# Feed-forward: first layer taken from x without its scale, scaled per token behind the product

### What does this kernel compute?

```python
def ffn(x, ...):                                   # called on layernorm(x), before and after the attention
    global_context = x.mean(axis=1, keepdims=True)   # mean over the 512 tokens
    gf = _global_net(global_context, ...)            # 128 -> 64 -> 32 -> 1: gelu, gelu, sigmoid
    out = x
    for _ in range(3):
        tf = _coupling_net(out, ...)                 # 128 -> 128 -> 64 -> 32 -> 1: three gelus, sigmoid
        combined = 0.7 * gf + 0.3 * tf
        coupling = 0.1 + adaptive_range * (combined - 0.5) * 2.0
        out = out + coupling * _twist(out)           # _twist swaps and signs the four quarters of the 128 features
    return out

x = x + 0.5 * ffn(layernorm(x))
x = x + attention(layernorm(x))                      # 16 heads of 8
x = x + 0.5 * ffn(layernorm(x))
```

### Which lines change?

In the first feed-forward ScalarE subtracts the mean and turns the sign (`xc` = mean - x), and TensorE transposes `xc`; in the second TensorE transposes `x` itself, and the first layer's weights (`w1`, `w1t`, `g1`) are centred on the chip in between (`center_weights`), which takes the mean out. The products are taken token by token, VectorE scales each by the token's inverse deviation (`take_z`, `take_u`), and the scaled first product is transposed for the gelu, which adds the bias in every cycle. The token sum becomes a product of the rows with the inverse deviations (`mean`). The order of the queues in both first cycles is new, both second states of GpSimd stand ahead of the last twists, and the products of zeros are other in number; the weights' second transfer loses `b1row` (128 columns).

```diff
-WARM = (9, 2, 1), 9, (2, 3, 2, 11), 6
-START_WARM = 3, 4
+WARM = 8, 7, (2, 3, 2), 6
+START_WARM = 2, 1, 3
...
                     state(n, 1, a, out2, tw1, out1, "out2_done")
+                for a in range(2):
                     pool.wait_ge(s(f"out2_done{a}"), n + 1)
                     twist(tw2, out2, a, "tw2_done", w("half_sign"))
...
-            def sum_tokens(n, a):
-                dve.wait_ge(s(f"xT_done{a}"), 2 * n + 1)
-                nc.vector.tensor_reduce(gm[:, a:a + 1], xT[:, a], AX_X, ALU.add).then_inc(s(f"gm_done{a}"), 1)
+            def scaled(n, dst, src, t):
+                if n == 0:
+                    return nc.vector.tensor_scalar(dst[:, t], src, rstd[:, t:t + 1], -1.0, ALU.mult, ALU.mult)
+                return nc.vector.tensor_scalar(dst[:, t], src, rstd[:, t:t + 1], None, ALU.mult)
             def take_z(n, a):
-
+                dve.wait_ge(s(f"ln_rstd{a}"), 2 * n + 1)
                 for k in range(HALF_T):
-                    dve.wait_ge(s(f"zu_ready{a}"), HALF_T * n + k + 1)
-                    last = nc.vector.tensor_tensor(zb[:, HALF_T * a + k], first_layer(a)[:, k, 0], w("b1row"), ALU.add)
-                last.then_inc(s(f"zb_done{a}"), 1)
-
-            def keep_u(n, a):
-
-                nc.vector.tensor_copy(us[:, tiles(a)], first_layer(a)[:, :, 1]).then_inc(s(f"us_done{a}"), 1)
+                    dve.wait_ge(s(f"z_ready{a}"), HALF_T * n + k + 1)
+                    scaled(n, z[0], first_layer(a)[:, k, 0], HALF_T * a + k).then_inc(s(f"z_done{a}"), 1)
+            def take_u(n, a):
+                for k in range(HALF_T):
+                    dve.wait_ge(s(f"u_ready{a}"), HALF_T * n + k + 1)
+                    last = scaled(n, u[0], first_layer(a)[:, k, 1], HALF_T * a + k)
+                last.then_inc(s(f"us_done{a}"), 1)
+            def take_mean(n):
+                dve.wait_ge(s("gm_ready"), n + 1)
+                nc.vector.tensor_copy(gm[:], ps[:, GLOBAL, MEAN_COL:MEAN_COL + 1]).then_inc(s("gm_done"), 1)
...
-                if c == 0:
-                    dve.wait_ge(s(f"zb_done{a}"), n + 1)
-                else:
-                    dve.wait_ge(s(f"u_done{a}"), n + 1)
+                dve.wait_ge(s(f"{('us_done', 'u_done')[c]}{a}"), n + 1)
+                dve.wait_ge(s(f"z_done{a}"), HALF_T * (CYCLES * n + c + 1))
                 for k in range(HALF_T):
                     t = HALF_T * a + k
-                    nc.vector.scalar_tensor_tensor(z[c + 1][:, t], first_layer(a)[:, k, 1], cc[:, c, a, k:k + 1],
-                                                   (zb, z[1])[c][:, t], ALU.mult, ALU.add).then_inc(s(f"z_done{a}"), 1)
+                    nc.vector.scalar_tensor_tensor(z[c + 1][:, t], u[c][:, t], cc[:, c, a, k:k + 1], z[c][:, t],
+                                                   ALU.mult, ALU.add).then_inc(s(f"z_done{a}"), 1)
             def next_u(n, a):
-                dve.wait_ge(s(f"us_done{a}"), n + 1)
                 for k in range(HALF_T):
-                    last = nc.vector.scalar_tensor_tensor(first_layer(a)[:, k, 1], first_layer(a)[:, k, 0], cc[:, 0, a, k:k + 1],
-                                                          us[:, HALF_T * a + k], ALU.mult, ALU.subtract, reverse1=True)
+                    t = HALF_T * a + k
+                    last = nc.vector.scalar_tensor_tensor(u[1][:, t], z[0][:, t], cc[:, 0, a, k:k + 1], u[0][:, t],
+                                                          ALU.mult, ALU.subtract, reverse1=True)
                 last.then_inc(s(f"u_done{a}"), 1)
...
             def feed_forward(n):
-                for a in range(2):
-                    sum_tokens(n, a)
+                if n == 0:
+                    normalise(0, 0, xs[0])
+                take_z(n, 0)
+                take_z(n, 1)
+                take_mean(n)
+                if n:
+                    normalise(2, 0, xs[2])
+                normalise(2 * n, 1, xs[2 * n])
+                take_u(n, 0)
                 if n == 0:
                     nc.vector.tensor_copy(ident_bf[:], w("ident")).then_inc(s("ident_ready"), 1)
-                    dve.wait_ge(s("rest_in"), 16)
-                take_z(n, 0)
+                    nc.vector.tensor_scalar(center[:], w("ident"), -1.0 / D, None, ALU.add).then_inc(s("center_ready"), 1)
                 dve.wait_ge(s("gth_done"), n + 1)
                 nc.vector.tensor_scalar(s0[:], gth[:].to_broadcast([P, HALF_T]), ar_gf[:], BASE_COUPLING, ALU.mult, ALU.add)\
                     .then_inc(s("s0_done"), 1)
                 dve.wait_ge(s("s0_done"), n + 1)
                 coupling(n, 0, 0)
                 next_z(n, 0, 0)
-                take_z(n, 1)
+                take_u(n, 1)
                 coupling(n, 0, 1)
                 next_z(n, 0, 1)
                 for a in range(2):
-                    keep_u(n, a)
                     next_u(n, a)
...
-            residual(0)
-            dve.wait_ge(s("y2_done"), 1)
-            token_stats(2, 0, xs[2])
-            aggregate(2, 0)
-            variance(2, 0)
-            residual(1)
-            dve.wait_ge(s("y2_done"), 2)
-            token_stats(2, 1, xs[2])
-            aggregate(2, 1)
-            variance(2, 1)
-            for a in range(2):
-                normalise(2, a, xs[2])
+            for a in range(2):
+                residual(a)
+            for a in range(2):
+                dve.wait_ge(s("y2_done"), a + 1)
+                moments(2, a, xs[2])
...
+            def subtract_mean(a, k):
+                t = HALF_T * a + k
+                act.wait_ge(s(f"ln_mv{a}"), 1)
+                nc.scalar.activation(xc[:, t], xs[0][:, t], ACT.Identity, bias=mv[:, t, 0:1], scale=-1.0).then_inc(s(f"xc_done{a}"), 1)
...
-                for a in range(2):
-                    take_xT(2 * n, a)
                 if n == 0:
+                    subtract_mean(0, 0)
+                    subtract_mean(0, 1)
+                    subtract_mean(1, 0)
+                    take_xT(0, 0)
+                    subtract_mean(1, 1)
+                    take_xT(0, 1)
                     act.wait_ge(s("weights_ready"), 2)
                     act.wait_ge(s("small_in"), 16)
-                for a in range(2):
-                    gelu1(first, a)
-                global1(n)
+                    act.wait_ge(s("rest_in"), 16)
+                else:
+                    for a in range(2):
+                        take_xT(2, a)
+                gelu1(first, 0)
+                if n == 0:
+                    global1(n)
                 gelu2(first, 0)
                 if n:
+                    global1(n)
+                    gelu1(first, 1)
                     global2(n)
-                gelu2(first, 1)
-                if n == 0:
+                else:
                     global2(n)
+                    gelu1(first, 1)
                 gelu3(first, 0)
-                global3(n)
+                if n:
+                    gelu2(first, 1)
+                    global3(n)
+                else:
+                    global3(n)
+                    gelu2(first, 1)
...
+            act.wait_ge(s("cw_ready"), 1)
+            copy(centered[:], ps[:, GLOBAL, CENTERED_COL:CENTERED_COL + 2 * D + 64]).then_inc(s("cw_done"), 1)
...
-            def transpose_x(call, a):
+            def transpose_x(call, a, k):
+                t = HALF_T * a + k
+                if call == 0:
+                    pe.wait_ge(s(f"xc_done{a}"), k + 1)
+                elif call == 1:
+                    pe.wait_ge(s(f"xn_done{a}"), HALF_T + k + 1)
+                else:
+                    pe.wait_ge(s("y2_done"), a + 1)
+                one = nc.tensor.transpose(ps[:, CHAIN[a], P * k:P * k + P], (xc, xn, xs[2])[call][:, t], w("ident"))
+                if k == HALF_T - 1:
+                    one.then_inc(s(f"xT_ready{a}"), 1)
+            def transpose_half(call, a):
                 for k in range(HALF_T):
-                    pe.wait_ge(s(f"xn_done{a}"), HALF_T * call + k + 1)
-                    last = nc.tensor.transpose(ps[:, CHAIN[a], P * k:P * k + P], xn[:, HALF_T * a + k], w("ident"))
-                last.then_inc(s(f"xT_ready{a}"), 1)
-
-            def layer1(n, a):
-                pe.wait_ge(s(f"xT_done{a}"), 2 * n + 1)
-                nc.tensor.matmul(ps[:, CHAIN[a], 0:HS], w("w1"), xT[:, a], start=True, stop=True)\
-                    .then_inc(s(f"L1_ready{a}"), HALF_T)
+                    transpose_x(call, a, k)
...
+            def first_weights(n, name):
+                if n == 0:
+                    return w(name)
+                return centered[:, {"w1": slice(0, D), "w1t": slice(D, 2 * D), "g1": slice(2 * D, 2 * D + 64)}[name]]
+            def first_product(n, name, column, a, k):
+                return nc.tensor.matmul(ps[:, ZU[a] + k, column:column + D], xT[:, a, P * k:P * k + P], first_weights(n, name),
+                                        start=True, stop=True)
+            def product_z(n, a):
+                pe.wait_ge(s(f"xT_done{a}"), 2 * n + 1)
```

(153 more changed lines are left out.)

### What does the profiler show before the change?

The page is one execution under the profiler, slowest core; times in us unless marked ns, Lnnn a source line. Parts: engine busy times, 40 slices in busy tenths (PEclk is TensorE's granted clock), DMA queues, the critical chain, the costliest instruction groups (busy, mean ns, idle before and its releaser), DMA issues.

```text
span 112.4 us, 2059 instructions; the slowest of 8 cores (111.7 to 112.4 us)
## 1 busy us (share of the span) xinstructions
PE 99.8 (89%) x747; PEld 48.8 (43%) x751; DVE 76.5 (68%) x184; ACT 71.6 (64%) x158; POOL 45.4 (40%) x92
## 2 busy tenths in 40 slices
PE   5959999976979598899899999999999999999980
PEld 2335766634823333333224332213434735576650
DVE  4672497295649979998999889794503395179652
ACT  4126464752184289999999998989977504645550
POOL 8361299933059999940101010100000037049980
PEclk9999999999999999999999999999999999999997
DMA  2942000000000000000000000000000000000002
GB/s 79 134 113 114 0 0 6 3 0 0 0 0 6 6 0 0 0 0 0 0 0 6 0 0 0 6 0 0 0 0 6 0 0 0 0 0 9 0 0 93
DMA packets 1018, 1.63 MB, mean 14 GB/s; under 512 B 112, under 2 KB 752, under 8 KB 1008
## 3 DMA queue, kind: packets, MB, share of 16 engines
q1 hardware_dynamic: 720, 0.99, 3.3%
q10 hardware_dynamic: 288, 0.51, 2.1%
HBM read 1.23 MB, written 0.26 MB: 13 GB/s over the span
## 4 chain that ended last, share of the span: by engine, by line
PE 38%; POOL 20%; ACT 15%; DVE 14%; DMA 5%; issue 4%; SPq 0%; DVEq 0%; POOLq 0%
PE ps L936 12%; ACT probs L708 9%; PE ps L920 6%; POOL out L302 5%; DMA smalls<-small 5%; POOL tw L291 5%; POOL out L299 4%; DVE nmax L534 4%; PE ps L898 3%; ACT qkst L591 3%; PE ps L871 3%; PE ps L754 2%; DVE x L454 2%; PE ps L741 2%; PE ps L731 2%
## 5 line engine op out<-in xcount | busy, mean ns | idle before, releaser
L534 DVE TENSOR_REDUCE nmax<-ps 128x2 f32<-128x1024 f32 x32 | 37.5, 1218 | 4.0 <-PE ps L898 4.0
L708 ACT ACTIVATE probs<-ps 128x512 f32<-128x512 f32 x64 | 33.6, 612 | 3.0 <-PE ps L920 2.8
L731 PE MATMUL ps<-warm 128*128 128x128 bf16 (+1 forms) x147 | 25.4, 298 | 1.3 <-POOL warm L278 1.1
L920 PE MATMUL ps<-qmst,qkst 64*128 64x512 bf16 x64 | 17.5, 381 | 0.7 <-ACT qmst L591 0.2
L936 PE MATMUL ps<-probs,vst 128*32 128x512 f32 (+1 forms) x160 | 16.9, 516 | 0.2
L731 PEld LDWEIGHTS ps<-warm 128*128 128x128 bf16 x151 | 12.7, 106 | 9.5 <-issue 4.2
L898 PE MATMUL ps<-qkst 64*128 64x512 bf16 x64 | 13.3, 382 | 1.0 <-DVE qkst L525 0.6
L283 POOL TENSOR_TENSOR rstd<-var,minus_half 128x2 f32<-128x2 f32 x6 | 4.2, 706 | 23.9 <-DVE var L383 23.8
L920 PEld LDWEIGHTS ps<-qmst,qkst 64*128 64x128 bf16 x64 | 4.9, 93 | 13.9 <-ACT probs L708 10.3
L871 PE MATMUL ps<-ident_bf,tok 128*128 128x128 bf16 x96 | 8.1, 220 | 2.4 <-POOL tok L255 1.5
L591 ACT ACTIVATE xT<-ps 128x256 f32<-128x256 f32 x6 | 2.2, 383 | 11.8 <-PE ps L736 11.8
(11 more groups left out here) (102 smaller groups left out, 153.9 us busy)
## 6 DMA issues: line engine op xcount, KB each, us to landing
larges<-large SPq DMA_DIRECT2D x1, 384.0 KB, 3.0
smalls<-small ACTq DMA_DIRECT2D x1, 369.0 KB, 6.1
out<-x SPq DMA_DIRECT2D x2, 128.0 KB, 1.8
smalls<-small SPq DMA_DIRECT2D x1, 196.0 KB, 5.8
x<-x ACTq DMA_DIRECT2D x1, 128.0 KB, 3.2
x<-x SPq DMA_DIRECT2D x1, 128.0 KB, 3.0
```

Of the source, the lines that this page charges most:

```text
L534: nc.vector.tensor_reduce(nmax[:, p, lt], ps[:, bank:bank + 2, :], AX_X, ALU.max, negate=True).then_inc(s("s_used"), 1)
L708: nc.scalar.activation(probs[:, of % SLOTS, S * at:S * at + S], ps[:, bank, :], ACT.Exp, scale=SCALE)\
L731: nc.tensor.matmul(ps[:, bank, 0:columns], warm[:, 0:P], warm[:, 0:columns], start=True, stop=True)
L920: last = nc.tensor.matmul(ps[:, bank, :], qkst[rows, p, 1, P * at:P * at + P], qmst[rows, p, :], start=True, stop=True)
```

### How fast was the old version?

| | us |
|---|---|
| median of 3 runs (lowest to highest) | 114.41 (114.38 to 114.62) |
| the profiled execution's own time | 114.19 |
| its span, slowest core (all cores) | 112.4 (111.7 to 112.4) |
| busy: TensorE, VectorE, ScalarE, GpSimd | 99.8, 76.5, 71.6, 45.4 |
| first feed-forward: first transpose, first coupling | 7.00, 13.18 |
| second feed-forward: residual of the attention, first coupling | 89.66, 99.49 |
| last VectorE instruction begins | 109.99 |

### What did the forecast say?

The prediction took a chain of small steps, with TensorE in program order, through each feed-forward's first coupling as the bound. +2.5 − 0.5 − 0.4 = +1.6 us on 114.41 gave 116.0 us, 8 in 10 between 114.4 and 117.6.

### Did it help?

The edit cost 13.5% of the run time.

The kernel after the change takes 130.24 us (median of 4 runs, 129.0 to 131.31) against 114.39 us in the runs beside it: a ratio of 1.135, 95% interval 1.126 to 1.144. Slower by 15.85 us, far outside the range that was forecast. The kernel before, too, loses TensorE's clock on one core in some executions (three of the fourteen beside the experiments, 119.39 to 121.59 us); executions that are longer in this way are left out of the ratios, but not out of the medians.

The account below looks back on a forecast made before the run.

Parts of the forecast that it names:

- road to the first coupling: First feed-forward, up to its first coupling: scaling, transposes and token sum delay the coupling to about 15.7 us from 13.18, +2.5 us.
- The direction: Whole kernel: predicted slower, chance 0.81; faster by over 0.2% had 0.14, within 0.2% had 0.05.
- the steps that the forecast added up to +1.6 us: Both feed-forwards: +2.5 us before the first coupling, −0.5 from GpSimd's order, −0.4 at the second feed-forward's start.
- The step that failed: Both feed-forwards: where the change acts, the path was taken to continue through the first coupling of each; no size given.
- GpSimd's order: Last cycle, where VectorE waits 2.05 us for GpSimd's second state: both states ahead of the twists give 0.5 us less.
- The second feed-forward's start: Second feed-forward before its first coupling: transposes no longer wait for normalised rows, but scalings and token sum remain; 0.4 us less.

### Why was the prediction wrong?

It forecast 116.0 us from a longer road to the first coupling, and 130.24 us was measured. The direction came true by luck: the steps that the forecast added up to +1.6 us come to about −0.2 us where the clock holds, and what made the kernel slower stood in none of them. The step that failed is the one that ended the path at the first coupling of each feed-forward and took the cycles behind it, and TensorE's clock, as unchanged.

- **The main cause was left out of the sum.** The forecast took the cycles behind the first coupling as they were, but for 0.5 us gained from GpSimd's order. The change moves the operand u (the scaled product with `w1t`) of VectorE's combination, which forms the next cycle's first layer, from PSUM to SBUF. Beside GpSimd's state instructions one combination then takes 0.84 us instead of 0.35, and it lies on the road from each coupling to the next transpose. With that operand alone moved to SBUF the kernel before took 125.45 us, 10.6 more; with it alone put back into PSUM the changed kernel took 124.31 us, 5.9 less. It is a wait for GpSimd, not the price of an SBUF read: the same kind of instruction with two SBUF tensors took 0.30 us each where GpSimd was idle.
- The Trainium skill, page "SBUF — State Buffer", section "Who interferes with whom", says that a VectorE instruction with two SBUF inputs contends with a GpSimd instruction that reads SBUF, and that one with at most one such input, outside the modes that use two ports, doesn't; the trace agrees, with 0.84 against 0.35 us.
- **The clock was left out, too.** The forecast listed the products of zeros, which keep TensorE busy, nowhere in its sum. The start has 8 instead of 12 of them, and TensorE then idles until the weights arrive: 0.5 to 2.3 us on seven cores of the changed kernel, which took 11.4 to 12.2 us from the first transpose to the first coupling. On core 3, where the weights came without such a wait, the first products ran at full speed and that road took 8.18 us. With the shorter start alone the kernel before took 120.82 us, 6.3 more: its first layer's products took 2.05 us instead of 1.10. With the start's twelve products alone put back the changed kernel took 127.22 us, 3.0 less. The page "TensorE: Matmul & The Clock Gate" of the Trainium skill, section "What's actually happening", says "the default state is throttled, and activity releases the throttle"; the nearly doubled durations agree.
- **The two feed each other.** Where the combinations were slow TensorE idled, and its clock fell to 0.50 (with the start's products put back it was busy 2.70 of 4 us just as the clock fell). With the operand alone moved to SBUF in the kernel before, the one core that kept its clock lost 5.1 us behind its first transpose and spanned 117.6 us, the seven others 120.1 to 122.8. So about half of that edit's price of 10.6 us is the wait itself; the rest is put down to the clock behind it. The two prices of 10.6 and 6.3 therefore need not add up exactly to the 15.85 us measured.
- **The road to the first coupling, forecast 2.5 us longer,** was 5.2 longer. At full clock, with both causes undone (u back in PSUM, twelve products of zeros at the start), it took 7.87 us (6.13 to 14.00, core 0) where the kernel before takes 6.18: 1.7 longer. The scalings, transposes and the token sum do lengthen it, by less than forecast. Nearly all of the other 3.5 us is the halved clock: with the start's twelve products alone put back, core 2 took 8.08 us for this road instead of 11.42.
- **The second feed-forward's start, forecast to gain 0.4 us,** gained 1.8 (8.06 us from the residual to the first coupling instead of 9.83). The coupling net's second layer began 4.8 us behind the residual instead of 5.9, although the token sum (0.95 us) stands ahead of it, and the chain behind it, in its new order, gave the rest.
- **GpSimd's order, forecast to give 0.5 us,** gave about 0.3 at full clock, with both causes undone: 15.22 us from the first coupling to the rotation of the attention (14.00 to 29.22) against 15.53 on the same core 0 of before. VectorE's wait for GpSimd's second state fell there from 1.68 to 0.61 us; what else changed in that stretch was not taken apart.

With the clock held and the operand in PSUM these structural terms nearly cancel: 1.7 − 0.3 − 1.8 us, with 0.2 lost in the last stretch (10.31 us instead of 10.15), is −0.2 (core 0 of both kernels), and one execution with both causes undone and seven more products of zeros in the first cycle took 114.14 us. With both causes undone alone the kernel took 120.24 us, still 5.4 above the 114.83 us of before beside it. In each of its executions two to four cores had a mean clock below 0.98, and in the one that was profiled it fell in the first feed-forward. What would keep it on all cores there stays open.

### What carries over to other kernels?

When an operand moves between PSUM and SBUF, look at what GpSimd does beside the instruction that reads it: a VectorE instruction with two SBUF tensors can take as long as the GpSimd instruction next to it (here 0.80 us beside 0.61 and 0.72), and on a chain that time returns in every cycle. Products that only fill time are part of the timing: price their removal by what TensorE's clock does afterwards, and look for the stretches in which it will wait. A chain that depends on the clock should be compared core by core, since one core that loses it sets the time.

### What was unexpected of the hardware?

- GpSimd's instructions lost nothing: 0.61 and 0.72 us in both kernels, while VectorE's beside them went from 0.35 to 0.84 us. VectorE waited although its record begins first (106.87 against 106.92 us).
- Once lost, the clock stayed low although TensorE was busy: on core 2 of the changed kernel it was at 0.50 from 8.5 to about 29 us, with 10.53 busy of 11 us in the second part of it.
- The clock column does not always show a slow start. In the kernel before with 8 products of zeros, core 2 reads 1.00 on average over its span, while its first products take 2.05 us instead of 1.10, just as on core 3, where 0.50 is recorded: at the start of these traces the durations tell the clock better than the column.
